# Four folds of squares of an eight-core graph block become adding DMA transfers, with new orders of the steps

## The chip, the cores and the metric

One Trainium2 chip; the kernel runs on all 8 of its cores at once. The metric is the device time in microseconds (us) of the slowest core. Each core has five engines with a queue of its own: TensorE (PE, with its weight loads as PEld), VectorE (DVE), ScalarE (ACT), GpSimd (POOL) and SyncE (SP), which issues most DMA transfers. Inside a queue the order is fixed; between queues only semaphores order the work.

## The reference

The input x has 64 rows of 128 x 512 numbers. A first graph layer compares the 512 nodes by the mean of their cosine similarities over the 64 rows, keeps the 153 most similar ones of each node, and mixes x by that graph. A second layer (language and gravity graphs) follows, each behind a residual and a layernorm. Only the first lines matter here:

```python
x_norm = xn / jnp.maximum(jnp.linalg.norm(xn, axis=-1, keepdims=True), 1e-12)
mean_sim = jnp.einsum('nbl,mbl->nm', x_norm, x_norm) / B      # xn is x transposed to (512, 64, 128)
...                                                           # top-k mask, degrees, xw, the mixing, layernorm
x = _layernorm(x + _L0_gnn_ref(x, adj, L0_gnn_bias), axis=-1)
x = _layernorm(x + _L1_gnn_ref(x, adj, ...), axis=-1)
```

## The kernel before

Every core computes the whole similarity of 512 x 512 by itself from all 64 rows (the function `similarity`, about the first half of the span) and then only its own 8 rows of the two layers (`graph_and_weights`, `layers`). The change touches `similarity` alone.

The rows of x come in pairs, u = 0 to 31, and the pairs in ten chunks of 2, 2, 4, 4, 4, 8, 8, 8, 8 and 16 rows (line 29), so that chunk 5 is pairs 8 to 11, chunk 6 pairs 12 to 15, chunk 7 pairs 16 to 19, chunk 8 pairs 20 to 23 and chunk 9 pairs 24 to 31. In the layout [128 partitions, rows of 512] a chunk goes through these steps:

- SP loads its rows into the ring `x_ring` of 32 rows (line 365), two rows per transfer. The first 16 rows load at once, those after them wait until the products `ml` are done (ring slots 16 to 23 hold the split language weights until then), and from row 30 on each waits for a step `scale`.
- ACT squares it in pieces of four rows into one of five slots of `sq` (`square`, line 410); 5.1 is the second piece of chunk 5.
- DVE folds it to one row: `add` adds a later piece onto the first (line 514), `two` halves four rows to two (line 519), `one` two rows to one (line 526). Chunks 0 and 1 are summed by PE instead.
- PE sums over partitions (`reduce`, line 634), ACT takes the root (line 417), DVE inverts it (`invert`, lines 534 and 536), ACT widens it (`widen`, line 425), PE transposes it into a PSUM bank (`expand`, line 642). `reduce` of a chunk also waits until the chunk two before it has been scaled, since both use one bank.
- For each pair DVE multiplies (`scale`, line 545), ACT rounds the result to float32r (`hi`, line 434), DVE takes what is left (`lo`, line 551), and PE adds eight groups of products for the pair (`gram`, lines 656, 660 and 663). There are four pair slots, so `hi` of pair u waits for `gram` of pair u - 4, and `scale` for `lo` of u - 4.

Beside this PE makes the product of the language weights (`ml0` to `ml3`, line 613), ACT and DVE split it (`mlhi`, `mllo`), and the first `gram` waits for that split. ACT also takes two exponentials (`exps`, lines 466 to 468), for which four small transfers behind the last load of x have to land; DVE makes the factors of the gate (`gates`, lines 572 to 584). POOL makes constants, and splits the weights v, o and g late in the stage.

What runs when is written out by hand in tables: `TENSOR_BEFORE`, `SCALAR_BEFORE`, `VECTOR_BEFORE` list the steps that an engine issues before its own step of pair u (before `gram`, `hi` and `lo`). The text calls this "slot u". `POOL_ORDER` is the order of POOL. A step `add6.1` in a table is an instruction of that engine in that place.

Of the kernel before, what the change touches and what calls it, by code (L numbers as in the profile page):

```python
# [5 lines left out]
ALU = mybir.AluOpType  # L6
# [7 lines left out]
P = 128  # L14
B, L, N = 64, 128, 512
NT = N // P
# [10 lines left out]
CHUNKS = [2, 2, 4, 4, 4, 8, 8, 8, 8, 16]  # L27
# [5 lines left out]
LOAD_ROWS, PIECE = 2, 4  # L33
LOADS = [(k, at, min(at + LOAD_ROWS, rows)) for k, rows in enumerate(CHUNKS) for at in range(0, rows, LOAD_ROWS)]
PIECES = [(k, i) for k, rows in enumerate(CHUNKS) for i in range(max(rows // PIECE, 1))]
AHEAD = 28
SQ_SLOTS, PAIR_SLOTS = 5, 4
TAIL_PAIRS = 2

TENSOR_BEFORE = {0: "warm20 ml0 ml1 ml2 reduce0 reduce1 ml3 expand0 reduce2 expand1 expand2 reduce3", 1: "reduce4",
                 2: "expand3", 4: "expand4", 5: "reduce5", 6: "expand5", 9: "reduce6", 10: "expand6", 13: "reduce7",
                 14: "expand7", 16: "reduce8", 19: "expand8", 20: "reduce9", 21: "expand9"}
SCALAR_BEFORE = {0: "wl0 wl1 wl2 wl3 square0 square1 root0 square2 root1 widen0 mlhi0 square3",
# [5 lines left out]
VECTOR_BEFORE = {0: "wlow0 wlow1 wlow2 wlow3 invert0 two2 one2 invert1 scale0 mllo0 two3 invert2 one3",  # L52
# [7 lines left out]
SUMMED_BY_TENSOR = (0, 1)  # L60
POOL_ORDER = ("vl0 vl1 vl2 ol0 ol1 ol2 ol3 vl3 gl0 gl1 gl2 gl3")

# [45 lines left out]
def steps_before(order, pair):  # L108

    steps = []  # L110
    for step in order.get(pair, "").split():
        name = step.rstrip("0123456789.")
        steps.append((name, [int(n) for n in step[len(name):].split(".") if n]))
    return steps
# [192 lines left out]
def similarity(nc, block, sem, c, banks, shared, x, adj, bias, w_lang, w_grav, w_v, w_o_t, gate, log_sigma, x_own):  # L307


    x_ring, sq, xn, xn_hi, xn_lo = (c[n] for n in ("x_ring", "sq", "xn", "xn_hi", "xn_lo"))  # L310
# [2 lines left out]
    hi_ready, lo_ready, grams_done, tile_done = (shared[n] for n in ("hi_ready", "lo_ready", "grams_done", "tile_done"))  # L313
    ml_split = shared["ml_split"]

    x_in = [sem(f"x_in{n}") for n in range(len(PIECES))]
    l_in = [sem(f"l_in{t}") for t in range(NT)]
    v_in, o_in, g_in, cleared, zeroed = sem("v_in"), sem("o_in"), sem("g_in"), sem("cleared"), sem("zeroed")
    squared, added_here, added_pool = sem("squared"), sem("added_here"), sem("added_pool")
# [8 lines left out]
    def piece_number(k, i):  # L328
        return PIECES.index((k, i))

    def squares(k, i=0):
        return sq[:, piece_number(k, i) % SQ_SLOTS, :, :]

    vector_adds = [(name, tuple(at)) for u in range(PAIRS_ALL) for name, at in steps_before(VECTOR_BEFORE, u)
                   if name in ("add", "two", "one")]
    pool_adds = [("row", tuple(at)) for name, at in steps_before({0: POOL_ORDER}, 0) if name == "row"]

    def piece_added(k, i):

        if ("add", (k, i)) in vector_adds:  # L340
            return added_here, vector_adds.index(("add", (k, i))) + 1
        return added_pool, max(n for n, (_, at) in enumerate(pool_adds) if at[:2] == (k, i)) + 1

    def row_added(k, i, r):
# [13 lines left out]
    @block.sync  # L358
    def _(sp):
        def load(n):  # L360
            k, a, b = LOADS[n]
            first = FIRST_ROW[k]
            rows = x[first:first + CHUNKS[k]].rearrange("b (p j) n -> (b p) j n", j=CHUNKS[k])
            at = first % RING_ROWS
            sp.dma_start(x_ring[:, at + a:at + b, :], rows[:, a:b, :]).then_inc(x_in[piece_number(k, a // PIECE)], 16)

        for t in range(NT):
            sp.dma_start(c["raw_l"][:, t, :], w_lang.rearrange("(t p) d -> p t d", p=P)[:, t, :]).then_inc(l_in[t], 16)
        for n, (k, a, b) in enumerate(LOADS):
            last = FIRST_ROW[k] + b  # L370
            ahead = AHEAD if k < len(CHUNKS) - 1 else RING_ROWS
            if last > ahead:

                sp.wait_ge(scaled, (last - ahead) // 2)
            elif last > RING_ROWS // 2:

                sp.wait_ge(ml_done, NT)
            load(n)
        sp.dma_start(c["adj"][:], adj).then_inc(small_in, 16)
        sp.dma_start(c["bias"][:], bias.rearrange("(p a) -> p a", a=1)).then_inc(small_in, 16)  # L380
        for name, source in (("gate", gate), ("log_sigma", log_sigma)):
            sp.dma_start(c[name][:], source.to_broadcast([P, 1])).then_inc(small_in, 16)
        sp.dma_start(c["raw_v"][:], w_v.rearrange("(t p) d -> p t d", p=P)).then_inc(v_in, 16)
        sp.dma_start(c["raw_o"][:], w_o_t.rearrange("(t p) d -> p t d", p=P)).then_inc(o_in, 16)
        for b in range(GROUP):
            sp.dma_start(c["x_sb"][:, b, :], x_own[b]).then_inc(shared["xb_in"][b], 16)

        sp.wait_ge(reduced, len(CHUNKS))
        sp.dma_start(c["raw_g"][:], w_grav.rearrange("(t p) d -> p t d", p=P)).then_inc(g_in, 16)

        sp.wait_ge(scaled, PAIRS_ALL - 2)
        for b in range(GROUP):
            sp.dma_start(c["x_next"][:, b, :], x_own[GROUP + b]).then_inc(shared["next_in"], 16)

    @block.scalar
    def _(act):
        def square(k, i=0):
            q, rows = piece_number(k, i), min(CHUNKS[k], PIECE)
            at = FIRST_ROW[k] % RING_ROWS + i * PIECE
            act.wait_ge(x_in[q], 16 * (rows // LOAD_ROWS))  # L400
            if q >= SQ_SLOTS:
                before = PIECES[q - SQ_SLOTS]
                if before[1] == 0:
                    act.wait_ge(reduced, before[0] + 1)
                else:
                    act.wait_ge(*piece_added(*before))
            elif q == SQ_SLOTS - 1:

                act.wait_ge(l_low, NT)
            nc.scalar.activation(sq[:, q % SQ_SLOTS, 0:rows, :], x_ring[:, at:at + rows, :], ACT.Square  # L410
                                 ).then_inc(squared, 1)
# [67 lines left out]
    @block.gpsimd  # L479
    def _(pool):  # L480
        def row(k, i, r):
            pool.wait_ge(squared, piece_number(k, i) + 1)
            if i > 1:
                pool.wait_ge(*row_added(k, i - 1, r))
            nc.gpsimd.tensor_tensor(squares(k)[:, r, :], squares(k)[:, r, :], squares(k, i)[:, r, :], ALU.add
                                    ).then_inc(added_pool, 1)

        def v_part(t):
            pool.wait_ge(v_high, t + 1)
            nc.gpsimd.tensor_tensor(c["v_lo"][:, t, :], c["raw_v"][:, t, :], c["v_hi"][:, t, :].bitcast(F32),  # L490
                                    ALU.subtract).then_inc(shared["v_split"], 1)

        def o_part(t):
            pool.wait_ge(o_high, t + 1)
            nc.gpsimd.tensor_tensor(c["o_lo"][:, t, :], c["raw_o"][:, t, :], c["o_hi"][:, t, :].bitcast(F32),
                                    ALU.subtract).then_inc(shared["o_split"], 1)

        def g_part(t):
            pool.wait_ge(g_high, t + 1)
            nc.gpsimd.tensor_tensor(c["g_lo"][:, t, :], c["raw_g"][:, t, :], c["g_hi"][:, t, :].bitcast(F32),  # L500
                                    ALU.subtract).then_inc(shared["g_split"], 1)

        make_constants(nc, pool, c, cleared, filled)
        work = {"row": row, "vl": v_part, "ol": o_part, "gl": g_part}
        for name, at in steps_before({0: POOL_ORDER}, 0):
            work[name](*at)

# [1348 lines left out]
```

## Time and profile before

| | us |
|---|---|
| median of 3 runs (lowest, highest) | 287.95 (287.6, 288.01) |
| the profiled execution | 287.79 |
| span of its slowest core, core 5 | 285.8 |
| spans of the eight cores | 282.4 to 285.8 |
| PE busy in the span | 268.9 (94%) |
| DVE busy | 220.0 (77%) |
| ACT busy | 161.0 (56%) |
| POOL busy | 52.3 (18%) |

The page gives the busy time of every engine, the granted clock of TensorE in each slice of the span, the transfers, and the chain of work that ended last. Matmuls overlap, so a busy PE says that work is queued without a break. The profiled execution is 2.0 us longer than its span, and 0.16 us shorter than the median.

### The profile page before, as it was taken

To read this page: it belongs to the slowest core of one execution; us is meant where nothing else is said; L and a number is where in the kernel's file an instruction comes from. 1 tells how busy PE (TensorE), PEld (TensorE's weight loads), DVE (VectorE), ACT (ScalarE), POOL (GpSimd) and SP (SyncE) were. 2 spreads that over 40 slices of the span, in tenths; PEclk is the share of its full clock that TensorE was granted. 3 is DMA by queue.
4 is the path that set the end of the run, shared out by engine and by line. 5 is a ranking of instruction groups with operands and counts; after the bars stand their busy time and mean duration, and the time that the engine had idled before them with its cause. 6 is when DMAs were issued, how large, how long until landed. Compare 5 with 4: busy or idle time off the path is not lost.

```text
span 285.8 us, 4103 instructions; the slowest of 8 cores (282.4 to 285.8 us)
## 1 busy us (share of the span) xinstructions
PE 268.9 (94%) x1496; PEld 228.9 (80%) x1496; DVE 220.0 (77%) x379; ACT 161.0 (56%) x263; POOL 52.3 (18%) x66
## 2 busy tenths in 40 slices
PE   8994899999999989999999999998999999999991
PEld 2893788988889778888878998786888987987870
DVE  2136979999999999999379759378987174697984
ACT  4365887576648636862159944006446233746764
POOL 5000000000000001999001236700000020121310
PEclk9975589999999999999999999999999999999998
DMA  7996984279557504022000000014000000000033
GB/s 148 300 285 201 215 322 143 82 183 311 169 156 250 193 0 149 0 80 69 0 1 3 0 3 2 0 30 117 3 0 2 0 0 0 3 0 0 19 131 147
DMA packets 10246, 26.56 MB, mean 93 GB/s; under 512 B 1392, under 2 KB 1520, under 8 KB 10224
## 3 DMA queue, kind: packets, MB, share of 16 engines
q1 hardware_dynamic: 10224, 26.29, 30.5%
q8 instruction: 12, 0.20, 0.3%
q14 instruction: 10, 0.08, 0.1%
HBM read 24.18 MB, written 2.10 MB: 92 GB/s over the span
## 4 chain that ended last, share of the span: by engine, by line
PE 56%; DVE 27%; issue 10%; ACT 5%; DVEq 0%; ACTq 0%
PE bank L656 10%; PE bank L1280 8%; PE bank L1278 8%; PE bank L1279 8%; DVE xn L545 6%; PE bank L663 5%; DVE xn_lo L551 4%; DVE sq L514 4%; PE bank L613 3%; PE bank L634 3%; PE bank L599 3%; DVE sq L519 2%; ACT signs L876 2%; DVE stats L1605 2%; PE bank L660 1%
## 5 line engine op out<-in xcount | busy, mean ns | idle before, releaser
L656 PE MATMUL bank<-xn_lo,xn_hi 128*128 128x512 f32 x256 | 96.0, 406 | 1.7 <-DVE xn_lo L551 1.7
L663 PE MATMUL bank<-xn_hi 128*128 128x256 f32 x256 | 72.4, 283 | 0.0
L656 PEld LDWEIGHTS bank<-xn_lo,xn_hi 128*128 128x128 f32 x256 | 49.0, 191 | 10.2 <-DVE xn_lo L551 2.1
L663 PEld LDWEIGHTS bank<-xn_hi 128*128 128x128 f32 x256 | 49.1, 192 | 2.8
L434 ACT ACTIVATE xn_hi<-xn 128x1024 fp32r<-128x1024 f32 x32 | 33.7, 1057 | 28.5 <-DVE xn L545 22.8
L545 DVE TENSOR_TENSOR xn<-x_ring,bank 128x1024 f32<-128x1024 f32 x32 | 38.2, 1213 | 4.5 <-PE bank L642 4.5
L551 DVE TENSOR_TENSOR xn_lo<-xn,xn_hi 128x1024 fp32r<-128x1024 f32 x32 | 40.4, 1271 | 0.0
L410 ACT ACTIVATE sq<-x_ring 128x2048 f32<-128x2048 f32 (+1 forms) x17 | 30.6, 1807 | 2.0 <-DMA x_ring<-in_x 1.9
L490 POOL TENSOR_TENSOR v_lo<-raw_v,v_hi 128x512 fp32r<-128x512 f32 x4 | 7.6, 1930 | 107.9 <-ACT v_hi L451 107.9
L660 PE MATMUL bank<-xn_hi 128*128 128x256 f32 x64 | 18.2, 284 | 0.0
L634 PEld LDWEIGHTS bank<-rows,sq 128*128 128x128 f32 x96 | 13.5, 218 | 3.7 <-issue 3.4
L514 DVE TENSOR_TENSOR sq<-sq 128x2048 f32<-128x2048 f32 x7 | 16.0, 2285 | 0.0
L634 PE MATMUL bank<-rows,sq 128*128 128x2 f32 (+3 forms) x96 | 13.3, 268 | 2.6 <-DVE xn L545 2.6
L1630 DVE TENSOR_TENSOR t_lo<-bank,t_hi 128x512 fp32r<-128x512 f32 x16 | 10.7, 682 | 6.5 <-ACT t_hi L1431 6.5
L1431 ACT ACTIVATE t_hi<-bank 128x512 fp32r<-128x512 f32 x16 | 9.3, 594 | 10.2 <-PE bank L1280 10.1
L1405 ACT ACTIVATE sd<-moments,eps 128x1 f32<-128x1 f32 x16 | 4.7, 296 | 18.0 <-DVE moments L1608 17.7
L1278 PE MATMUL bank<-vo_hi,xw_hi 128*128 128x512 f32 x32 | 12.9, 403 | 0.0
L1280 PE MATMUL bank<-vo_hi,xw_lo 128*128 128x512 f32 x32 | 12.5, 392 | 0.0
L660 PEld LDWEIGHTS bank<-xn_hi 128*128 128x128 f32 x64 | 12.5, 195 | 0.0
L1279 PE MATMUL bank<-vo_lo,xw_hi 128*128 128x512 f32 x32 | 12.5, 390 | 0.0
L519 DVE TENSOR_TENSOR sq<-sq 128x1024 f32<-128x1024 f32 x8 | 9.8, 1219 | 1.4 <-ACT sq L410 1.4
L1579 DVE TENSOR_TENSOR y<-bank,column 128x512 f32<-128x512 f32 x8 | 5.3, 690 | 6.5 <-PE bank L851 6.5
(252 smaller groups left out, 613.2 us busy)
## 6 DMA issues: line engine op xcount, KB each, us to landing
x_ring<-in_x SPq DMA_DIRECT2D x32, 512.0 KB, 7.8
x_sb<-in_x_own SPq DMA_DIRECT2D x8, 256.0 KB, 6.5
out<-raw_o SPq DMA_DIRECT2D x8, 256.0 KB, 2.0
raw_l<-in_L_gnn_W_lang SPq DMA_DIRECT2D x4, 256.0 KB, 3.9
raw_v<-in_L_gnn_W_V SPq DMA_DIRECT2D x1, 1024.0 KB, 9.4
raw_o<-in_L_gnn_W_O SPq DMA_DIRECT2D x1, 1024.0 KB, 11.7
raw_g<-in_L_gnn_W_grav SPq DMA_DIRECT2D x1, 1024.0 KB, 5.5
x_next<-in_x_own SPq DMA_DIRECT2D x4, 256.0 KB, 3.4
```

The costliest lines, as they stand in the source:

```text
L410: nc.scalar.activation(sq[:, q % SQ_SLOTS, 0:rows, :], x_ring[:, at:at + rows, :], ACT.Square).then_inc(squared, 1)
L434: nc.scalar.activation(xn_hi[:, s, :, :], xn[:, s, :, :], ACT.Copy).then_inc(hi_ready, 1)
L514: nc.vector.tensor_tensor(squares(k), squares(k), squares(k, i), ALU.add).then_inc(added_here, 1)
L545: nc.vector.tensor_tensor(xn[:, u % PAIR_SLOTS, :, :], x_ring[:, at:at + 2, :], norm_bank(k)[:, None, :].to_broadcast([P, 2, N]), ALU.mult ...
L551: nc.vector.tensor_tensor(xn_lo[:, s, :, :], xn[:, s, :, :], xn_hi[:, s, :, :].bitcast(F32), ALU.subtract).then_inc(lo_ready, 1)
L634: last = nc.tensor.matmul(norm_bank(k)[:, t * rows:(t + 1) * rows], squares(k)[:, j, tile_cols(t)], c[f"rows{rows}"][:], start=(j == 0), s ...
L656: nc.tensor.matmul(banks[t][:], left, xn_lo[:, s, j, :], start=first, stop=last_row and t > 0, skip_group_check=True)
L660: nc.tensor.matmul(banks[0][:, a * P:(b + 1) * P], left, xn_hi[:, s, j, a * P:(b + 1) * P], start=False, stop=last_row, skip_group_check=True)
L663: return nc.tensor.matmul(hh(banks, t).rearrange("p (m n) -> p m n", n=P), left, blocks[:, a:b + 1:b - a, :], start=False, stop=last_row, ...
L1278: nc.tensor.matmul(out_ap, lh, rh, start=first, stop=False)
L1279: nc.tensor.matmul(out_ap, lh, rl, start=False, stop=False)
L1280: return nc.tensor.matmul(out_ap, ll, rh, start=False, stop=last)
```

## The change

Four of the seven steps `add` (6.1, 7.1, 8.1 and 9.1) leave the queue of VectorE. Each becomes one DMA transfer with an adding write, from one slot of `sq` into another (4 rows of 512 floats on 128 partitions, 1 MB), issued by GpSimd as soon as the piece is squared; a semaphore of its own (`landed`) tells when it is complete, and `two` of the chunk (for 9.1 `add9.2`) waits for it. The semaphores of the loads of x are shared by pieces ten apart, which makes room for the new ones. The loads of the language weights stay ahead of those of x (`LOADS_BEFORE_W = 0`). All four orders are new.

```diff
+X_SEMS = 10
+LOADS_BEFORE_W = 0
...
-TENSOR_BEFORE = {0: "warm20 ml0 ml1 ml2 reduce0 reduce1 ml3 expand0 reduce2 expand1 expand2 reduce3", 1: "reduce4",
-                 2: "expand3", 4: "expand4", 5: "reduce5", 6: "expand5", 9: "reduce6", 10: "expand6", 13: "reduce7",
-                 14: "expand7", 16: "reduce8", 19: "expand8", 20: "reduce9", 21: "expand9"}
-SCALAR_BEFORE = {0: "wl0 wl1 wl2 wl3 square0 square1 root0 square2 root1 widen0 mlhi0 square3",
-                 1: "root2 square4 widen1 widen2 mlhi1 mlhi2 mlhi3", 2: "square5.0", 3: "root3 square5.1 widen3",
-                 4: "root4 square6.0 square6.1", 6: "widen4 square7.0", 7: "root5 square7.1 widen5", 11: "square8.0",
-                 12: "root6 square8.1 widen6", 13: "square9.0", 16: "root7 square9.1 widen7", 17: "square9.2",
-                 18: "exps square9.3", 20: "root8 widen8", 22: "root9 widen9", 24: "vh0 vh1 vh2 vh3", 25: "oh0",
...
-VECTOR_BEFORE = {0: "wlow0 wlow1 wlow2 wlow3 invert0 two2 one2 invert1 scale0 mllo0 two3 invert2 one3",
-                 1: "two4 mllo1 mllo2 scale1 mllo3 scale2 scale3 one4", 2: "invert3", 3: "add5.1",
-                 4: "scale4 scale5 two5 invert4 one5", 6: "scale6 add6.1", 7: "invert5 two6 scale7 scale8",
-                 8: "scale9 scale10", 9: "one6", 10: "scale11", 11: "add7.1 invert6",
-                 12: "two7 scale12 one7 scale13", 13: "scale14", 15: "scale15 add8.1 invert7",
-                 16: "two8 scale16 one8 scale17", 17: "add9.1", 18: "scale18 scale19 add9.2", 19: "add9.3 invert8",
...
+TENSOR_BEFORE = {0: "warm20 ml0 ml1 reduce0 ml2 ml3 reduce1 expand0 reduce2 expand1", 1: "reduce3 expand2",
+                 2: "reduce4", 3: "expand3", 5: "expand4 reduce5", 6: "expand5", 9: "reduce6", 10: "expand6",
+                 11: "reduce7", 14: "expand7", 15: "reduce8", 18: "expand8", 21: "reduce9", 22: "expand9"}
+SCALAR_BEFORE = {0: "wl0 wl1 wl2 wl3 square0 square1 root0 square2 widen0 mlhi0 mlhi1 mlhi2 mlhi3 root1 square3",
+                 1: "root2 widen1 square4 square5.0", 2: "widen2 square5.1 root3", 3: "square6.0",
+                 4: "widen3 square6.1 root4", 5: "square7.0", 6: "widen4 root5", 7: "widen5 square7.1",
+                 9: "square8.0", 12: "root6 square8.1 widen6 square9.0", 14: "square9.1 root7",
+                 16: "widen7 square9.2 exps", 19: "root8 square9.3 widen8", 23: "root9",
+                 24: "widen9 vh0 oh0 vh1 vh2 vh3", 25: "oh1 oh2 oh3", 28: "gh0 gh1 gh2 gh3"}
+VECTOR_BEFORE = {0: "wlow0 wlow1 wlow2 wlow3 invert0 two2 one2 mllo0 mllo1 mllo2 scale0 mllo3 invert1 two3 invert2",
+                 1: "one3 scale1 two4", 2: "one4 scale2 scale3", 3: "invert3 add5.1", 4: "scale4 two5",
+                 5: "scale5 invert4 one5", 6: "scale6 invert5 scale7", 7: "scale8", 8: "scale9", 9: "two6",
+                 10: "one6 scale10 scale11", 11: "invert6", 12: "two7 one7 scale12 scale13 scale14",
+                 13: "scale15 invert7", 16: "two8 one8 scale16 scale17 scale18", 18: "invert8", 19: "scale19 gates",
+                 20: "add9.2 scale20 scale21", 22: "add9.3 two9 one9 scale22 scale23 invert9", 24: "scale24 scale25",
+                 25: "scale26 scale27", 28: "scale28 scale29", 29: "scale30", 30: "scale31"}
...
-POOL_ORDER = ("vl0 vl1 vl2 ol0 ol1 ol2 ol3 vl3 gl0 gl1 gl2 gl3")
+POOL_ORDER = ("acc6.1 acc7.1 acc8.1 acc9.1 vl0 vl1 ol0 ol1 ol2 ol3 vl2 gl0 vl3 gl1 gl2 gl3")
...
+            loads = sum(min(CHUNKS[c_], PIECE) // LOAD_ROWS for c_, _ in PIECES[q % X_SEMS:q + 1:X_SEMS])
+            act.wait_ge(x_in[q % X_SEMS], 16 * loads)
...
+        def accumulate(k, i):
+
+            pool.wait_ge(squared, piece_number(k, i) + 1)
+            if i > 1:
+                pool.wait_ge(*piece_added(k, i - 1))
+            nc.gpsimd.dma_start(squares(k), squares(k, i), accum_op=ALU.add).then_inc(landed[k, i], 16)
```

## Rows read from the trace of the kernel before

**Rows 1.** Stretches of core 5: busy us of each engine, PE clock, DMA share, GB/s.

```profile
18.00:20.00 2.00, 2.00 (x9) 2.00 (x10) 1.81 (x2) 1.23 (x5) 0.00 (x0) 0.50 1.00 317
20.00:40.00 20.00, 14.78 (x66) 12.90 (x66) 16.68 (x27) 14.52 (x21) 0.00 (x0) 0.55 0.85 246
80.00:100.00 20.00, 19.23 (x120) 16.78 (x119) 19.96 (x17) 14.13 (x16) 0.00 (x0) 1.00 0.61 205
```

**Rows 2.** Waits of PE from 33 to 146 us: total us, times, longest.

```profile
PE bank L656 <- DVE xn_lo L551: 1.7, 2, 1.1
PE bank L642 <- ACT inv_wide L425: 0.2, 1, 0.2
```

**Rows 3.** Timeline of DVE in a stretch where it never pauses.

```profile
62.94 0.68 DVE L526 TENSOR_TENSOR sq<-sq 128x512 f32<-128x512 f32 x1
63.54 1.22 DVE L551 TENSOR_TENSOR xn_lo<-xn,xn_hi 128x1024 fp32r<-128x1024 f32 x1
64.67 1.21 DVE L545 TENSOR_TENSOR xn<-x_ring,bank 128x1024 f32<-128x1024 f32 x1
...
66.94 2.28 DVE L514 TENSOR_TENSOR sq<-sq 128x2048 f32<-128x2048 f32 x1
69.14 0.34 DVE L534 RECIPROCAL inv<-root 128x32 f32<-128x32 f32 x1
```

**Rows 4.** Timeline of PE at the start: start us, us, instruction, idle before it.

```profile
8.27 0.41 PE L613 MATMUL bank<-l_hi 128*128 128x128 f32 x1
...
14.19 3.93 PE L634 MATMUL bank<-rows,sq 128*128 128x2 f32 x32
...
24.11 1.84 PE L634 MATMUL bank<-rows,sq 128*128 128x4 f32 x8 [1.40 <-DVE xn L545]
28.54 1.97 PE L642 MATMUL bank<-ident,inv_wide 128*128 128x128 f32 x8 [2.59 <-ACT inv_wide L425]
31.74 1.84 PE L634 MATMUL bank<-rows,sq 128*128 128x4 f32 x8 [1.23 <-DVE xn L545]
...
33.78 0.78 PE L656 MATMUL bank<-xn_lo,xn_hi 128*128 128x512 f32 x1
```

**Rows 5.** Timeline of ACT: the squares of chunk 2, and the exponentials' first table load.

```profile
16.14 1.90 ACT L410 ACTIVATE sq<-x_ring 128x2048 f32<-128x2048 f32 x1
...
90.53 1.28 ACT L466 ACT_TABLE_LOAD   x1
```

**Rows 6.** Timeline of PE later: one reduce, one pair, one expand.

```profile
38.74 0.95 PE L634 MATMUL bank<-rows,sq 128*128 128x4 f32 x8
...
107.47 0.49 PE L656 MATMUL bank<-xn_lo,xn_hi 128*128 128x512 f32 x1 [1.05 <-DVE xn_lo L551]
...
110.58 0.60 PE L642 MATMUL bank<-ident,inv_wide 128*128 128x128 f32 x4
```

**Rows 7.** Timeline of DVE: the first step of the gate's factors.

```profile
129.93 1.32 DVE L572 TENSOR_SCALAR mask<-ident 128x128 f32<-128x128 f32 x1
```

**Rows 8.** DMA issues: engine, count, KB each, us from issue to landing.

```profile
raw_o<-in_L_gnn_W_O SPq DMA_DIRECT2D x1, 1024.0 KB, 11.7
raw_g<-in_L_gnn_W_grav SPq DMA_DIRECT2D x1, 1024.0 KB, 5.5
log_sigma<-in_L_gnn_log_sigma SPq DMA_DIRECT2D x1, 0.5 KB, 7.1
```

**Rows 9.** Timeline of SP: the issue of the last small load.

```profile
82.51 0.58 SPq L382 DMA_DIRECT2D log_sigma<-in_L_gnn_log_sigma  x1
```

**Rows 10.** Stretch of core 4, columns as in rows 1.

```profile
16.00:18.00 2.00, 2.00 (x16) 1.96 (x17) 0.94 (x1) 1.78 (x4) 0.00 (x0) 1.00 1.04 315
```

**Rows 11.** Timeline of PE on core 4, just ahead of its first pair.

```profile
29.42 0.59 PE L648 MATMUL bank<-self_b,ident_b 128*128 128x128 bf16 x4
```

**Rows 12.** POOL by line: busy us, mean ns of one, idle before.

```profile
L495 POOL TENSOR_TENSOR o_lo<-raw_o,o_hi 128x512 fp32r<-128x512 f32 x4 | 8.1, 2055 | 0.0
L1551 POOL TENSOR_TENSOR ml_lo<-y,ml_hi 128x512 fp32r<-128x512 f32 x3 | 3.9, 1297 | 7.8 <-ACT ml_hi L1447 7.8
```

More of the change, by code:

```diff
@@ L314, in similarity @@
     ml_split = shared["ml_split"]
-    x_in = [sem(f"x_in{n}") for n in range(len(PIECES))]
+    x_in = [sem(f"x_in{n}") for n in range(X_SEMS)]
     l_in = [sem(f"l_in{t}") for t in range(NT)]
@@ L336, in similarity @@
     pool_adds = [("row", tuple(at)) for name, at in steps_before({0: POOL_ORDER}, 0) if name == "row"]
+    landed = {tuple(at): sem(f"landed{at[0]}_{at[1]}") for name, at in steps_before({0: POOL_ORDER}, 0) if name == "acc"}
     def piece_added(k, i):
@@ L341, in piece_added @@
             return added_here, vector_adds.index(("add", (k, i))) + 1
+        if (k, i) in landed:
+            return landed[k, i], 16
         return added_pool, max(n for n, (_, at) in enumerate(pool_adds) if at[:2] == (k, i)) + 1
@@ L364, in load @@
             at = first % RING_ROWS
-            sp.dma_start(x_ring[:, at + a:at + b, :], rows[:, a:b, :]).then_inc(x_in[piece_number(k, a // PIECE)], 16)
-        for t in range(NT):
-            sp.dma_start(c["raw_l"][:, t, :], w_lang.rearrange("(t p) d -> p t d", p=P)[:, t, :]).then_inc(l_in[t], 16)
+            sp.dma_start(x_ring[:, at + a:at + b, :], rows[:, a:b, :]).then_inc(x_in[piece_number(k, a // PIECE) % X_SEMS], 16)
         for n, (k, a, b) in enumerate(LOADS):
+            if n == LOADS_BEFORE_W:
+                for t in range(NT):
+                    sp.dma_start(c["raw_l"][:, t, :], w_lang.rearrange("(t p) d -> p t d", p=P)[:, t, :]
+                                 ).then_inc(l_in[t], 16)
             last = FIRST_ROW[k] + b
@@ L399, in square @@
             at = FIRST_ROW[k] % RING_ROWS + i * PIECE
-            act.wait_ge(x_in[q], 16 * (rows // LOAD_ROWS))
+            loads = sum(min(CHUNKS[c_], PIECE) // LOAD_ROWS for c_, _ in PIECES[q % X_SEMS:q + 1:X_SEMS])
+            act.wait_ge(x_in[q % X_SEMS], 16 * loads)
             if q >= SQ_SLOTS:
@@ L503, in _ @@
         make_constants(nc, pool, c, cleared, filled)
-        work = {"row": row, "vl": v_part, "ol": o_part, "gl": g_part}
+        work = {"row": row, "acc": accumulate, "vl": v_part, "ol": o_part, "gl": g_part}
         for name, at in steps_before({0: POOL_ORDER}, 0):
```

3 rows, old and new, of tables (SCALAR_BEFORE, VECTOR_BEFORE) are left out of this document.

## The prediction

> **What bounds the kernel now.** I read the stretches of the span first. From 80 to 100 us VectorE is busy for 19.96 of 20 us and TensorE for 19.23, both without a hole one could see [rows 1]. Which of the two is the bound is told by TensorE's waits: after its first pair it waits only 1.7 us for `lo` and 0.2 us for `widen`, up to the end of the stage [rows 2]. So VectorE is full and yet almost nobody waits for it. Four folds fewer are 4 x 2.20 us = 8.8 us of its time (a fold starts at 66.94, the next step at 69.14 [rows 3]), but by themselves they can return no more than those 1.9 us.
>
> The large loss lies ahead of the first pair. The timeline of TensorE at the start shows three holes (1.40, 2.59 and 1.23 us) between short steps, a granted clock of 0.50 (the lower level of 1.2 GHz) from 18 us on, and the first product of pair 0 at 33.78 us only [rows 1, 4]. In those 20 us it is busy for 14.78, much of it at the low clock [rows 1]. The new orders act there, and that is where I look for the gain.
>
> **The start.** Before, `expand2` (half of the eight at 28.54) and `reduce3` (31.74) run ahead of pair 0, and each waits for a step of VectorE or ScalarE [rows 4]. In the new order both come behind pair 0, and `ml2`, `ml3` fill the place between the two first reduces. The new chain, step by step: `ml0`, `ml1` and `ml2` take from 8.27 to 14.19 us, 1.97 each, and the two reduces of 16 products behind them 3.93, so 1.97 each too [rows 4]. The new order has one reduce and one more `ml` by the same time: `reduce0`, `ml2` and `ml3` end at 14.19 + 1.97 + 1.97 = 18.1 us. Then `reduce1`: 16 products, 2.0 us at the high clock or twice 1.84 = 3.7 us at the low one [rows 4]; I take the low one, since a reduce and idle time stood ahead of the fall before: 21.8. `expand0` 0.9 (half of 1.97 less the overlap): 22.7. `scale0` 1.2: 23.9 [rows 3]. From there two branches run to pair 0. TensorE and ScalarE: `reduce2` 1.84, root 0.2, `widen1` 0.6, `expand1` 1.0: 27.5. VectorE: `mllo3` (half of a 1.13 us step), `invert1` 0.5, `two3` 1.13, `invert2` 0.5, `lo0` 1.2: 27.8 [rows 3, 4]. ScalarE's squares of chunk 2 began at 16.14 without waiting for a load, so they end by 18.04, ahead of this chain [rows 5]. Pair 0 thus starts at about **27.8 instead of 33.8: -6.0 us**. With `reduce1` at the high clock it is 1.7 us more.
>
> What moves behind pair 0 must be paid there: `reduce3` 0.8 and `expand2` 0.4 at the high clock, **+1.2** (0.95 and 0.60 us less their overlaps [rows 6]). Then the first chunks have to feed TensorE. A chunk of two pairs costs VectorE 4 x 1.13 + 1.13 + 0.6 + 0.5 = 6.8 us [rows 3] and TensorE 2 x 3.1 + 1.2 = 7.4 (a pair from 107.47 to 110.58 [rows 6]), so TensorE just stays the bound, but the loop reduce, root, invert, widen, expand is now in sight of it. Between 0 and 2 us; I take **+0.8**, the nearest thing being a 1.05 us wait [rows 6].
>
> **The folds.** In chunks of four pairs VectorE's load falls from 8 x 1.13 + 2.2 + 2.2 = 13.4 us to 11.2, against 4 x 3.1 + 1.2 = 13.6 of TensorE [rows 3, 6]. The waits [rows 2] should go: **-1.9**. Two new ones come: `root6` is queued in slot 12 of ScalarE, behind `hi11`, while TensorE wants `expand6` ahead of pair 10, and `square8.1` (1.9 us [rows 5]) stands between `root6` and `widen6`: about **+0.7**. `add9.2`, `add9.3` and `gates` now follow each other in slots 19 to 22; the first step of `gates`, of 128 columns, took 1.32 us beside POOL's work [rows 7]; POOL has none then in the new order, and VectorE has 13.6 - 11.2 = 2.4 us to spare in each chunk, so I put nothing for it.
>
> **The transfers.** No row shows an adding transfer or one that POOL issues. A plain one of 1 MB landed after 5.5 us alone and 11.7 us behind another [rows 8]; the adding one reads two streams, so I bound it by 5.5 and 2 x 11.7 = 23.4 us and take 9, nearer to the lone one, as the DMA engines are loaded to 0.61 [rows 1]. From `square7.1` (slot 7) to `two7` (slot 12) lie five pairs of 3.1 us less about one pair of VectorE's lead, 12 us; the others have as much (8.1: slots 12 to 16) or more. VectorE leads by one pair more, so TensorE feels it from about 15 us. At 9 us the transfers cost **0**. Issuing costs VectorE nothing, and behind the waits in POOL's queue stand only `vl0` and its fellows, whose inputs come in slot 24; nobody waits. SP issues no more than before. The shared semaphores cost nothing, as a piece ten further on is loaded long after, and the language weights stay ahead of x.
>
> **The small loads.** `exps` moves from slot 18 to 16 and the last load of x from slot 15 to 13: the same three slots. Before, the last small load was issued at 82.51, landed 7.1 us later at 89.6, and `exps` began at 90.53 [rows 5, 8, 9]: a margin of 0.9 us. Now `accumulate` 9.1 runs at the same time. Between 0 and 3 us; I take **+0.5**.
>
> **Sum:** -6.0 + 1.2 + 0.8 - 1.9 + 0.7 + 0.5 = **-4.7 us**. The stages after the similarity are untouched and move as one. The profiled execution of 287.79 becomes 283.1; from the median, 0.16 us higher, 283.2. Forecast: **283.2 us**. Its own range is 281.5 (`reduce1` at the high clock, 1.7 less) to 286 (feeding at 2, small loads at 2 more).
>
> **The rivals.**
> 1. *The transfers are slow (ends slower).* Place: `two7` and `two8` on VectorE. Every us beyond 15 reaches TensorE, and it decides from 15 + 4.7 = 19.7 us. At the upper bound of 23.4 the sum is -4.7 + 8.4 = +3.7: 291.7. For it: two streams and loads of x beside them. Against: 5.5 us for a lone megabyte [rows 8]. Chance 0.11.
> 2. *VectorE keeps POOL from starting the transfers (slower too).* POOL and VectorE hinder each other: a subtraction on POOL takes 2.05 us beside VectorE's `lo` and 1.30 us elsewhere [rows 12], and a step of 128 columns on VectorE 1.32 us beside it [rows 7]. VectorE is full for the whole stretch [rows 1]. If POOL could start a transfer only once VectorE stops, VectorE would stop at the step that wants it, for the whole 9 us, of which TensorE's lead covers 3: 4 x 6 = +24, 307. Chance 0.03, as POOL's work was slowed and not stopped. The Trainium skill has such a rule, page "SBUF — State Buffer", section "SBUF: two separate sides": descriptors made on GpSimd wait while VectorE copies through the ports that the two share. Its section "Who interferes with whom" excepts `tensor_tensor`, the form of VectorE's folds, `scale` and `lo`; no run here shows either yet.
> 3. *The clock falls earlier.* On core 4 the clock was still 1.00 from 16 to 18 us, and its first pair came some 4 us earlier than on core 5 (the step at 29.42 is the last before it, against 33.78 [rows 4, 10, 11]), so cores differ, and the slowest sets the time. If on one core `reduce0` is enough for a fall, `ml3`, `reduce1` and all behind it run at half speed: 3 us of the 6.0 are lost. 286.2. Chance 0.12.
> 4. *The small loads or the loads of x are delayed* by adding transfers on the same DMA engines: `exps` waits, and `hi16` behind it on ScalarE, then `lo16`, then pair 16; or `square7.1` with `hi7` behind it. 3 us: 286. Chance 0.12.
> 5. *The change does not do what it says*: TensorE starts sooner but starves. If reduce, root, invert, widen and expand (2.5 us) don't overlap with VectorE's 6.8 us, chunks 2 to 4 take 9.3 instead of 7.4 us each: 5.7 us, and the kernel is back at 287.9. Chance 0.10.
>
> **How the numbers follow.** Chances: forecast 0.52, rivals 0.11, 0.03, 0.12, 0.12, 0.10. This kernel can be told from no change from about 0.2% or 0.6 us on. Faster: 0.52 + 0.12 + 0.12 and a fifth of rival 5 = 0.78. Same: most of the rest of rival 5, 0.07. Slower: rivals 1 and 2 and a last bit of rival 5, 0.15. The range goes from 280.0 (high clock for `reduce1`, no feeding losses) to 287.4, leaving out rivals 1 and 2 and what of rival 5 ends higher.
>
> **What would show it.** In the new profile: pair 0 at 26 to 28 us; no hole longer than 0.7 us in TensorE after it; landings of the four transfers under 12 us, and no wait of VectorE for them; `exps` without a wait. Wrong if VectorE waits for a transfer in `two` or `add`, or if TensorE waits for `lo` in the first eight pairs for more than 2 us.

## The result and the profile after

The changed kernel takes 295.92 us (median, 294.73 to 296.38) against 287.91 before: a ratio of 1.0274, interval 1.0242 to 1.0306. It is 8 us slower where 283.2 was forecast, and outside the range. Some executions ran some cores at a lower clock all through; the comparisons leave them out, so that e9, e10 and e15 rest on one execution each and e11 on the spans of four cores.

Pair 0 starts early, as forecast. The timeline of TensorE on the slowest core, core 0, shows the first and the last product of the stage:

```profile
26.67 0.77 PE L670 MATMUL bank<-xn_lo,xn_hi 128*128 128x512 f32 x1
...
152.70 0.28 PE L677 MATMUL bank<-xn_hi 128*128 128x256 f32 x1
```

Pair 0 starts at 26.67 instead of 33.78 [rows 4], 7.1 us sooner. But the stage's last product, which stood at 144.80 on core 5 before, comes at 152.70. Behind it nothing changed: 293.8 - 152.7 = 141.1 us to the end of the span, 285.8 - 144.8 = 141.0 before. So the stage lost 7.1 + 7.9 = 15.0 us between its first and last product. The waits of TensorE from its first pair on and those of ScalarE (total us, times, longest) say where:

```profile
PE bank L670 <- DVE xn_lo L565: 11.5, 3, 8.4
PE bank L656 <- ACT inv_wide L432: 0.5, 1, 0.5
...
ACT sq L417 <- DMA x_ring<-in_x: 16.6, 10, 3.5
ACT scal L473 <- DMA log_sigma<-in_L_gnn_log_sigma: 8.7, 1, 8.7
```

The first row answers to the 1.7 us in [rows 2]. Before, ScalarE's squares waited 1.9 us for loads of x in the whole stage, and the exponentials not at all. The largest hole can be followed from engine to engine in the timelines of ACT, DVE and PE:

```profile
84.13 1.92 ACT L417 ACTIVATE sq<-x_ring 128x2048 f32<-128x2048 f32 x1 [3.50 <-DMA x_ring<-in_x]
86.07 1.28 ACT L473 ACT_TABLE_LOAD   x1
96.01 0.20 ACT L473 ACTIVATE scal<-gate 128x1 f32<-128x1 f32 x1 [8.66 <-DMA log_sigma<-in_L_gnn_log_sigma]
...
97.73 2.93 ACT L441 ACTIVATE xn_hi<-xn 128x1024 fp32r<-128x1024 f32 x3
...
98.80 2.36 DVE L565 TENSOR_TENSOR xn_lo<-xn,xn_hi 128x1024 fp32r<-128x1024 f32 x2 [10.61 <-ACT xn_hi L441]
...
100.08 0.80 PE L670 MATMUL bank<-xn_lo,xn_hi 128*128 128x512 f32 x1 [8.42 <-DVE xn_lo L565]
```

`exps` stands in ScalarE's queue ahead of `hi16`; while it waits for 512 bytes, `hi16`, then `lo16`, then pair 16 stand still. A second hole of TensorE, 2.6 us near 56 us, has the same form with a load of x: `square7.1` waits for it, with `hi7` and `lo7` behind it.

```profile
54.15 1.91 ACT L417 ACTIVATE sq<-x_ring 128x2048 f32<-128x2048 f32 x1 [3.04 <-DMA x_ring<-in_x]
```

What is behind the late bytes is seen in the DMA issues (KB each, median us to landing) and the queues (packets, MB, share of 16 engines over the span):

```profile
q1 hardware_dynamic: 10224, 26.29, 29.9%
q0 software_dynamic: 576, 4.19, 6.9%
...
x_ring<-in_x SPq DMA_DIRECT2D x32, 512.0 KB, 10.0
sq<-sq POOLq DMA_DIRECT2D x4, 1024.0 KB, 11.5
...
log_sigma<-in_L_gnn_log_sigma SPq DMA_DIRECT2D x1, 0.5 KB, 16.2
```

The transfers landed after 8.4 to 12.2 us, and VectorE never waited for one on any core. But `log_sigma` took 16.2 us instead of 7.1 [rows 8] and a load of x 10.0 instead of 7.8. 6.9% of 293.8 us is 20.3 us of all 16 DMA engines, 5.1 us for each transfer. The engines had little more room than that. Stretches of before that were not shown (columns as in [rows 1]):

```profile
40.00:60.00 20.00, 20.00 (x128) 17.90 (x127) 17.70 (x19) 13.79 (x12) 0.00 (x0) 1.00 0.42 120
60.00:80.00 20.00, 19.85 (x124) 17.46 (x122) 19.97 (x20) 12.63 (x11) 0.00 (x0) 1.00 0.79 236
```

and the stretches of after, core 0:

```profile
20.00:40.00 20.00, 16.86 (x99) 14.79 (x99) 17.38 (x27) 16.24 (x18) 0.00 (x0) 0.83 0.96 267
40.00:60.00 20.00, 16.97 (x101) 14.51 (x100) 15.71 (x18) 13.18 (x14) 1.90 (x2) 0.97 0.84 209
60.00:80.00 20.00, 19.53 (x117) 17.24 (x116) 17.94 (x21) 13.25 (x14) 1.71 (x2) 0.94 1.00 262
80.00:100.00 20.00, 11.66 (x74) 10.20 (x72) 8.73 (x9) 7.79 (x11) 0.00 (x0) 0.91 0.88 265
100.00:120.00 20.00, 19.72 (x111) 17.34 (x112) 19.45 (x25) 7.65 (x10) 0.00 (x0) 0.92 0.07 16
```

With the two of [rows 1], before used 20 x (0.85 + 0.42 + 0.79 + 0.61) = 53.4 of the 80 us from 20 to 100. Adding 20.3 gives 73.7; after shows 20 x (0.96 + 0.84 + 1.00 + 0.88) = 73.6. The transfers take most of the 26.6 us that were free, and the loads that fall beside one come late. How late is seen in the packets of 84 to 88 us, while the fourth transfer (issued at 78.43) is under way: of after, and then of before.

```profile
q0 software_dynamic: 92, 0.75, 90.3%
q1 hardware_dynamic: 99, 0.23, 16.2%
```

```profile
q1 hardware_dynamic: 642, 0.44, 44.3%
```

Beside 92 packets of the transfer, which take 90.3% x 4 us x 16 / 92 = 0.63 us each, the loads move 99 packets and 0.23 MB in 4 us, where they moved 642 and 0.44 MB before. Three of the four small loads have one number for each of the 128 partitions, so they are short in bytes but not in pieces. That the number of pieces makes the wait was not tried by itself.

The same view of the stage as a whole, from the first to the last product of TensorE, of before and then of after:

```profile
33.78:144.80 111.02, 109.02 (x659) 96.24 (x656) 102.35 (x105) 67.66 (x76) 22.70 (x12) 0.98 0.44 140
```

```profile
26.67:152.70 126.03, 113.90 (x671) 100.25 (x668) 98.92 (x105) 69.93 (x78) 27.47 (x16) 0.94 0.59 167
...
91.60:100.00 8.40, 0.06 (x1) 0.00 (x0) 1.20 (x2) 3.96 (x7) 0.00 (x0) 0.78 0.86 319
```

Of the 15.0 us, 126.03 - 113.90 less 111.02 - 109.02 = 10.1 are idle time of TensorE. The other 4.9 are busy time: 1.2 for the moved steps, as forecast, and about 3.7 are left for the clock. Its rows agree: 0.06 x 126.03 - 0.02 x 111.02 = 5.3 us of full-speed time more than before, of which 0.22 x 8.40 = 1.8 fall into the hole itself and cost nothing.

### The profile page after: what moved, and what is told of

Its sections match the earlier page's. It is cut to its first block, busy times and chain, and to the rows that moved or that the text cites. A ratio compares the mean times of both kernels' runs of the same rounds, so it can differ in the third digit from the quotient of the medians.

```text
span 293.8 us, 4103 instructions; the slowest of 8 cores (286.5 to 293.8 us)
## 1 busy us (share of the span) xinstructions
PE 268.2 (91%) x1496; PEld 228.3 (78%) x1496; DVE 212.7 (72%) x375; ACT 160.1 (55%) x263; POOL 57.1 (19%) x70
## 4 chain that ended last, share of the span: by engine, by line
PE 48%; DVE 18%; DMA 16%; ACT 8%; issue 7%; SPq 2%; DVEq 0%; ACTq 0%
DMA x_ring<-in_x 10%; PE bank L670 10%; PE bank L1294 8%; PE bank L1292 8%; PE bank L1293 8%; DMA log_sigma<-in_L_gnn_log_sigma 5%; PE bank L677 5%; DVE xn L559 3%; DVE xn_lo L565 2%; ACT signs L890 2%; DVE sq L533 2%; DVE stats L1619 2%; DVE sq L528 2%; PE bank L674 1%; PE bank L1312 1%
## 5 line engine op out<-in xcount | busy, mean ns | idle before, releaser
L670 PE MATMUL bank<-xn_lo,xn_hi 128*128 128x512 f32 x256 | 99.1, 416 | 11.5 <-DVE xn_lo L565 11.5
L677 PE MATMUL bank<-xn_hi 128*128 128x256 f32 x256 | 73.8, 288 | 0.0
L670 PEld LDWEIGHTS bank<-xn_lo,xn_hi 128*128 128x128 f32 x256 | 50.5, 197 | 21.0 <-DVE xn_lo L565 12.6
L565 DVE TENSOR_TENSOR xn_lo<-xn,xn_hi 128x1024 fp32r<-128x1024 f32 x32 | 41.8, 1326 | 16.1 <-ACT xn_hi L441 16.1
L677 PEld LDWEIGHTS bank<-xn_hi 128*128 128x128 f32 x256 | 50.5, 197 | 3.0
L674 PE MATMUL bank<-xn_hi 128*128 128x256 f32 x64 | 18.5, 289 | 0.0
L500 POOL DMA_DIRECT2D sq<-sq x4 | 3.6, 902 | 70.3 <-ACT sq L417 70.3
L1445 ACT ACTIVATE t_hi<-bank 128x512 fp32r<-128x512 f32 x16 | 9.3, 592 | 10.3 <-PE bank L1294 10.2
L1419 ACT ACTIVATE sd<-moments,eps 128x1 f32<-128x1 f32 x16 | 4.7, 295 | 17.9 <-DVE moments L1622 17.7
L648 PEld LDWEIGHTS bank<-rows,sq 128*128 128x128 f32 x96 | 11.6, 191 | 3.6 <-issue 2.8
L648 PE MATMUL bank<-rows,sq 128*128 128x2 f32 (+3 forms) x96 | 11.6, 248 | 2.4 <-DVE xn L559 1.7
L674 PEld LDWEIGHTS bank<-xn_hi 128*128 128x128 f32 x64 | 12.8, 201 | 0.0
L1571 POOL TENSOR_TENSOR on_diag_g<-raw_o,ident 128x512 f32<-128x512 f32 x1 | 1.8, 1802 | 43.5 <-ACT raw_o L1451 43.5
## 6 DMA issues: line engine op xcount, KB each, us to landing
sq<-sq POOLq DMA_DIRECT2D x4, 1024.0 KB, 11.5
```

Source lines behind the costliest of these rows:

```text
L565: nc.vector.tensor_tensor(xn_lo[:, s, :, :], xn[:, s, :, :], xn_hi[:, s, :, :].bitcast(F32), ALU.subtract).then_inc(lo_ready, 1)
L648: last = nc.tensor.matmul(norm_bank(k)[:, t * rows:(t + 1) * rows], squares(k)[:, j, tile_cols(t)], c[f"rows{rows}"][:], start=(j == 0), s ...
L670: nc.tensor.matmul(banks[t][:], left, xn_lo[:, s, j, :], start=first, stop=last_row and t > 0, skip_group_check=True)
L674: nc.tensor.matmul(banks[0][:, a * P:(b + 1) * P], left, xn_hi[:, s, j, a * P:(b + 1) * P], start=False, stop=last_row, skip_group_check=True)
L677: return nc.tensor.matmul(hh(banks, t).rearrange("p (m n) -> p m n", n=P), left, blocks[:, a:b + 1:b - a, :], start=False, stop=last_row, ...
```

## Experiments

Three theories. A: the transfers fill the DMA engines, so that small loads and loads of x land late. B: the new orders starve TensorE by themselves. C: the clock, fallen, makes the loss by itself, without long waits. A fourth (D) came up later: VectorE, full as it is, takes back what the start gives.

**Transfers or orders.** In e3 the orders are new and the four folds back on VectorE:

```diff
-9: "two6"   12: "two7 ...   16: "two8 ...
+9: "add6.1 two6"   12: "add7.1 two7 ...   16: "add8.1 two8 ...   17: "add9.1"
-POOL_ORDER = ("acc6.1 acc7.1 acc8.1 acc9.1 vl0 ...
+POOL_ORDER = ("vl0 ...
```

> The new orders with the four folds back on VectorE (6.1, 7.1 and 8.1 just ahead of the step two of their chunk, 9.1 in slot 17), and no transfer by GpSimd. Theory A: no waits for late loads; TensorE starts early as in the changed kernel, and VectorE's 8.8 us more cost 0 to 4 us: 281 to 285 us, faster than before. Rival B: 290 us or more. Rival C: 290 us or more.

Measured, as a ratio to before: 1.017 (1.0133 to 1.0207), 292 us, so A's 281 to 285 missed. No row of a transfer is left, yet TensorE waits: 3.3 us for `lo` in five pieces and 3.2 for folded squares. So the orders need the relief of VectorE. In e4 the orders are the old ones, with the four folds as transfers:

```diff
-6: "scale6 add6.1"   11: "add7.1 invert6"   15: "scale15 add8.1 invert7"   17: "add9.1"
+6: "scale6"          11: "invert6"          15: "scale15 invert7"
+POOL_ORDER = ("acc6.1 acc7.1 acc8.1 acc9.1 vl0 ...
```

> The old orders with the four folds as adding transfers, and nothing else of the change. Theory A: the loads behind the transfers come late here too; the exponentials in slot 18 wait for 3 us or more, and the time is 289 to 293 us. Rival B: the old orders have no starving place, 286 to 288 us. Rival C: the start is the old one, so the clock is as before: 286 to 288 us.

Measured: 1.023 (1.0206 to 1.0255), 294.5 us, the size that A wanted but not its way: the exponentials waited on no core. Here the form of rival 1 does occur, at `add9.2` and on every core; VectorE on core 2, behind the transfer issued at 86.06:

```profile
100.86 2.29 DVE L527 TENSOR_TENSOR sq<-sq 128x2048 f32<-128x2048 f32 x1 [4.94 <-DMA sq<-sq]
```

**The stage without transfers.** In e5 each transfer is a small write of POOL, in e8 a plain copy:

```diff
-            nc.gpsimd.dma_start(squares(k), squares(k, i), accum_op=ALU.add).then_inc(landed[k, i], 16)
+            nc.gpsimd.memset(c["exp_idle"][:], 0.0).then_inc(landed[k, i], 1)          # e5
+            nc.gpsimd.dma_start(squares(k), squares(k, i)).then_inc(landed[k, i], 16)  # e8
```

> The changed kernel without its four adding transfers: GpSimd sets one small column in place of each, so the second pieces of chunks 6 to 9 (9.1 of chunk 9) are left out of the norms. Theory A (the transfers fill the DMA engines, so that the small loads and the loads of x land late): the exponentials wait under 3 us instead of 8.7, ScalarE waits for x under 6 us instead of 16.6, and the time is 281 to 285 us. Rival B (the new orders starve TensorE by themselves): 289 us or more, with waits in the same places.

> The changed kernel with plain copies in place of the adding transfers (the second pieces overwrite the first and the sums are left out). It measures what the adding costs the DMA engines: an adding packet of 8192 bytes occupies its engine for 0.63 us. If the adding doubles it, a plain one takes 0.32 us, the loads behind it wait half as long, and the exponentials wait 4 to 6 us instead of 8.7. If all the cost is in the transfer itself, the packet and the waits stay as they are.

Both whole times (near 400 us) stand for other work behind the stage (80 pairs of top-k steps on VectorE that after does not run, 104 us), so only the stage is read. Its last product comes at 137.3 to 142.5 us over the cores in e5 and at 138.3 to 146.6 in e8, against 141.4 to 144.8 before and 145.4 to 152.7 after. On the slowest core the orders without transfers gain 2.3 us, the adding transfers cost 10.2 on top and plain copies 4.1. So B falls as the main cause. It is not nothing, though: in e5 the exponentials still wait 1.4 to 4.6 us over the cores, where under 3 was expected, and ScalarE waits 5.4 to 11.3 us for x. TensorE hardly feels it: its waits from 25 us on are 2.2 to 4.5 us, against 8.8 to 14.2 in after. In e8 the exponentials wait 3.5 to 7.3 us. The queue row of e8's page, over a span of 394.0 us:

```profile
q0 software_dynamic: 576, 4.19, 2.5%
```

2.5% of 394.0 is 9.9 us for the same bytes: an adding transfer holds the engines 20.3 / 9.9 = 2.1 times as long as a copy.

**The small loads sooner.** In e2 the four small loads are issued ahead of the ninth load of x, in e6 ahead of the 19th:

```diff
+            if n == 18:          # 8 in e2
+                sp.dma_start(c["adj"][:], adj).then_inc(small_in, 16)
+                ...              # bias, gate, log_sigma; no longer behind the loop
```

> The changed kernel with the four small loads issued ahead of the ninth load of x instead of behind the last one. Theory A: the wait of the exponentials (8.7 us) and most of TensorE's longest wait (8.4 us) go, the waits of ScalarE for x stay at over 10 us: 285 to 289 us. If the small loads are the whole of it: 281 to 284 us. Rival B: the exponentials do not wait, so the orders are mended: also 281 to 284. Rival C: no change, 294 to 296 us.

> The changed kernel with its four small loads issued ahead of the nineteenth load of x (after 40 us, where the DMA engines have a pause) instead of behind the last. Theory A: no wait of the exponentials; the waits for x behind the transfers stay, 10 us or more of ScalarE, 2 to 4 us of TensorE: 285 to 288 us on the slowest core. If the late loads of x cost nothing: 281 to 284.

Measured: 1.0042 (1.0022 to 1.0062) and 1.0078 (1.0028 to 1.0129); e6, at 290.2 us, is above the 285 to 288 that A gave it. The wait of `exps` is gone in both. What stays are late loads of x: ScalarE on the slowest cores waits 18.8 us for them in e2 and 17.9 in e6; TensorE there, from its first pair on, waits 5.5 us for `widen` in e2, and 4.5 for `lo` and 2.5 for `widen` in e6.

**GpSimd adds by itself.** e7 is e6 with sixteen additions of one row each on POOL (`row6.1.0` to `row9.1.3` in `POOL_ORDER`) for the four transfers.

> The same, and GpSimd adds the four pieces itself, row by row (16 additions of 128 x 512), instead of by transfers: the DMA engines and VectorE are both free of the folds. Theory A: no late loads; an addition takes GpSimd 1.3 to 2.1 us, a piece 5 to 8, within the 12 us that there are: 281 to 285 us, faster than before. Rival: VectorE and GpSimd hinder each other, VectorE's steps beside it get longer by 0.1 us or more each, and TensorE waits for lo: 287 or more.

Measured: 1.0197 (1.0155 to 1.0239). No transfer competes with the loads any more, and it is still slower than before: POOL is no way out. Its rival expectation holds. VectorE from 40 to 100 us on core 3 (busy us, mean ns):

```profile
L566 DVE TENSOR_TENSOR xn_lo<-xn,xn_hi 128x1024 fp32r<-128x1024 f32 x17 | 26.3, 1563 | 0.8 <-ACT xn_hi L442 0.8
L560 DVE TENSOR_TENSOR xn<-x_ring,bank 128x1024 f32<-128x1024 f32 x16 | 19.0, 1210 | 0.0
```

A `lo`, which took 1.22 us [rows 3], takes 1.56 beside POOL's additions, a `two` 1.76 instead of 1.22; `scale` is as before. That gives back 5.8 us in `lo` and 2.2 in `two`, most of the 8.8 us of the four folds, and VectorE is busy for 58.95 of the 60 us.

**The start alone.** e9 has the new order of the first slots, the old one from slot 4 on (`widen3` in slot 3), and all folds on VectorE.

> The new orders of the first four slots alone; from slot 4 on the old orders, the four folds on VectorE, no transfers. Theory A (the start's gain is real and the transfers' pressure on the DMA engines eats it): first product of pair 0 at 25.7 to 27 us, the last of the stage 3 to 4 us ahead of the kernel before (138 to 141), 283.5 to 285. Rival D (VectorE is full from the first pair on, so TensorE, started earlier, only waits for it): the same first product, holes of 3 to 5 us of TensorE between 40 and 110 us, waits for lo and for squares, the stage's end where it was, 286.5 to 288.

Measured: 286.46 us, against 287.01 to 287.89 of before. Core 0 has its first product at 25.83, 7 us sooner; VectorE is then busy for 58.82 of the 60 us from 40 to 100, and TensorE waits in small pieces:

```profile
PE bank L671 <- DVE xn_lo L566: 2.8, 4, 1.0
PE bank L657 <- ACT inv_wide L433: 2.1, 2, 1.4
```

A start that is 7 us sooner is worth about 1 us while VectorE is full: rival D.

**Half the transfers, and loads sooner.** e10 is e6 with `add6.1` and `add8.1` back on VectorE. e11 is e6 with one number changed:

```diff
-AHEAD = 28
+AHEAD = 32
```

A load of x waits until so many rows less have been scaled; 32 rows, the whole ring, lets it start two pairs sooner.

> The changed kernel with the small loads ahead of the 19th load of x, and two of the four transfers (6.1 and 8.1) as folds of VectorE again. Theory A: each transfer takes some 5 us of all DMA engines, so with half of them ScalarE's waits for x fall from 16 to 18 us to below 8 us and the hole of TensorE near 56 us goes; VectorE gets 4.4 us back to do, which TensorE feels little: 285 to 288. Theory B (the orders starve TensorE): holes of 4 to 6 us stay, with VectorE's folds ahead of them, 289 to 291.

> The changed kernel with the small loads ahead of the 19th load of x, and each load of x issued two pairs (some 6 us) sooner, as the ring of 32 rows allows. If the loads of x come late because they are issued late into a full queue: ScalarE's waits for x shrink from 16 to 18 us to below 5, the holes near 56 and 69 us go, 284 to 287. If the DMA engines have no room at all between 20 and 100 us, issuing sooner changes nothing (waits within 3 us of 16 to 18, 288 to 291).

e10: 285.91 us, within what A gave. ScalarE's wait for x is 4.8 to 10.3 us on cores 2, 3, 6 and 7 of its profile, against 12.7 to 18.4 in e6; A wanted it below 8. e11 gave no time that can be compared (its ratio was 1.0422), but cores 2, 3, 6 and 7 of its profile had spans of 278.3 to 283.1 us, against 282.4 to 285.8 before. So e12 repeats it, e13 has the earlier loads without the earlier small loads, and e14 is before with the earlier loads:

> The kernel of e11_x_earlier once more (small loads ahead of the 19th load of x, and each load of x issued two pairs sooner), since that comparison was disturbed; its undisturbed cores had spans of 277 to 283 us. Theory A (the harm is only that loads come late behind the transfers, and leaves with an earlier issue): 283 to 285.5, faster than before by 0.8 to 1.7%. Rival (the prediction's sum was wrong in its gains too, nothing beyond no change is to be had): 286.5 to 288.5.

> The changed kernel with one number altered: each load of x is issued two pairs sooner; the small loads stay behind the last load of x, whose issue comes some 6 us sooner with it. If the late issue of loads is the whole cause: ScalarE's wait for the small loads shrinks from 8.7 us to below 3, no hole of TensorE over 2 us, 284 to 286. If the small loads suffer from their many short pieces rather than from the time of their issue: the hole near 90 us stays at 4 to 8 us, 289 to 294.

> Control: the kernel before with the same number altered (each load of x issued two pairs sooner), no transfers. Theory A: its loads of x were in time already, nothing is gained, within 0.4% of the kernel before (287 to 289). If the earlier issue is a gain of its own, with no bond to the transfers: 284 to 286.5.

| loads of x | small loads behind x | small loads in the middle |
|---|---|---|
| as changed | 1.0274 (after) | 1.0078 (e6) |
| two pairs sooner | 1.0137, 1.0089 to 1.0186 (e13) | **0.9886**, 0.9866 to 0.9907 (e12) |

The control e14 is at 0.9998 (0.9989 to 1.0007): before, its loads were in time. The two repairs together take back 3.9%, 11 us, and e12 beats both kernels, at 0.9886 x 287.75 = 284.5 us, within A's 283 to 285.5. Its waits of TensorE (from its first pair on) and ScalarE on the slowest core, core 7, and the stage's last product there:

```profile
PE bank L649 <- DVE sq L541: 1.5, 1, 1.5
...
PE bank L671 <- DVE xn_lo L566: 0.4, 1, 0.4
PE bank L657 <- ACT inv_wide L433: 0.4, 1, 0.4
...
ACT sq L418 <- DMA x_ring<-in_x: 10.8, 8, 4.2
...
141.37 0.28 PE L678 MATMUL bank<-xn_hi 128*128 128x256 f32 x1
```

The transfers are as long as they were (median landing 10.8 us, 7.2% of the 16 engines). They only no longer stand ahead of what TensorE needs next. ScalarE still waits 10.8 us for x, and as long (10.9) in e15, which has no transfers: its wait alone is no measure of the loss. In e13 the small loads kept their place behind the last load of x and still met the fourth transfer, though SP issued the last one at 75.36, 4.5 us sooner than in after: the fourth transfer was issued sooner too, at 72.42 instead of 78.43. ACT and PE on its slowest core, core 7:

```profile
93.07 0.20 ACT L473 ACTIVATE scal<-gate 128x1 f32<-128x1 f32 x1 [10.27 <-DMA log_sigma<-in_L_gnn_log_sigma]
...
97.14 0.80 PE L670 MATMUL bank<-xn_lo,xn_hi 128*128 128x512 f32 x1 [10.46 <-DVE xn_lo L565]
```

The hole and the time are those of the second branch of its expectation: an issue that is only somewhat sooner doesn't help the small loads.

**Do the transfers earn anything?** e15 is e12 with the four folds back on VectorE.

> The kernel of e12_x_small with the four folds back on VectorE (loads of x sooner, small loads sooner, new orders, no transfers). Theory A (the transfers do give their 8.8 us of VectorE back once the loads are in time): without them VectorE is the bound again, holes of TensorE of 5 to 7 us for squares and lo, 287 to 291, slower than e12 by 1 to 2%. Rival (with loads in time the start alone makes the gain, and the transfers add nothing): within 0.4% of e12, 284 to 286.

Measured: 292.12 us in its profile, above A's 287 to 291, against 284.44 in e12's. The waits of TensorE:

```profile
PE bank L657 <- ACT inv_wide L433: 3.2, 3, 1.6
PE bank L649 <- DVE sq L541: 3.1, 2, 2.2
PE bank L671 <- DVE xn_lo L566: 2.5, 4, 1.0
```

So with loads in time and in these orders the four transfers give 7.7 us. Without them VectorE is the bound again. The new orders are made for the transfers, though: against e9, which has the old orders from slot 4 on and no transfer, e12 is 2.0 us faster.

## Why the prediction was wrong

**The start** (-6.0): right in place; 7.1 us on the slowest cores, pair 0 at 25.7 to 26.7 over all cores, just within or below the 26 to 28 that was to be seen. The size is in part luck. The chain took the high clock for `ml2` and `ml3` and the low one for `reduce1`, and on core 0 it was the other way round: the clock was 0.53 from 16 to 18 us, under `ml2` and `ml3`, and `reduce1` took 1.84 us instead of 3.7. The two misses differ by the 1.1 us that pair 0 came ahead of 27.8.

```profile
16.00:18.00 2.00, 2.00 (x10) 2.00 (x9) 0.00 (x0) 1.59 (x1) 0.00 (x0) 0.53 1.08 291
...
18.73 1.84 PE L648 MATMUL bank<-rows,sq 128*128 128x2 f32 x16
```

**The folds** (-1.9): the mechanism was right, but start and folds were summed as if they stood apart. e9 has the start alone and gets about 1 us, where the sum's first three terms say -4.0; e15 against e12 puts the folds at 7.7 us. While VectorE is full an earlier start becomes waits, so the gain needs both. Put together they come close: e12, with the loads in time, ends 3.3 us below before, where the sum said 4.7.

**The transfers** ("At 9 us the transfers **cost 0**"): the step that failed. That VectorE would not wait for one was right, and their landing (median 11.5 us, longest 12.2) near what was named (9 in the sum, under 12 as the sign). But they were priced by who waits for them, and not by who shares the engines with them. The load of the engines was taken from one stretch, 0.61; the four stretches from 20 to 100 us leave 26.6 of 80 us free, and the transfers take 20.3, just where loads are due. What was put at 0 cost 10.2 us on the slowest core (e5 against after), small loads included.

**The small loads** ("Between 0 and 3 us; I take +0.5"): the second failed term, for the same reason. It was bounded without a row of a small load behind an adding transfer; the wait became 8.7 us and the hole 8.4. Counting the same three slots between the last load and `exps` was not enough either: in e5, without any transfer, `exps` waits 1.4 to 4.6 us. The margin of 0.9 us that the prediction itself worked out was to be read as a warning, since one transfer in front takes 5.1 us.

**Rival 4** named this mechanism with both its chains, by `exps` down to pair 16 and by `square7.1`, but for one meeting of 3 us and at a chance of 0.12. It was 11 us by the table of the two repairs. **Rival 1** is not what happened: its place, `two7` and `two8`, never waited; only e4, with the old orders, shows a wait for a transfer, at `add9.2`. **Rival 2** falls: POOL took 0.86 us to issue each of the later transfers and they landed in 11.5 us, while VectorE was busy for 17.94 of the 20 us from 60 to 80. That agrees with the exception in the Trainium skill, page "SBUF — State Buffer", section "Who interferes with whom". **Rival 3**: its early fall did come on core 0 (0.53 from 16 to 18 us), but the clock was back at 1.00 from 18 to 24 us, and no core had its first pair later than 26.7. What the clock lost more than before stands at the two holes, where TensorE stood idle and the clock went to 0.50 behind it (from 60 to 62 us and from 98 to 102). Stretches of after, core 0:

```profile
56.00:64.00 8.00, 5.68 (x24) 4.97 (x25) 6.96 (x7) 4.82 (x5) 0.86 (x1) 0.79 1.01 259
64.00:90.00 26.00, 25.53 (x164) 22.73 (x163) 21.47 (x23) 16.09 (x15) 1.71 (x2) 1.00 0.99 260
90.00:104.00 14.00, 5.58 (x26) 4.66 (x25) 5.17 (x7) 7.08 (x11) 0.00 (x0) 0.76 0.63 230
```

0.21 x 8 + 0.24 x 14 = 5.0 of the 5.3 us. In e12, without the holes, the mean granted clock of the cores is 0.973 to 0.985, in after 0.950 to 0.977. So C is a consequence of the holes and not the cause, as far as these rows show.

**Rival 5** is half right: the orders do starve TensorE if VectorE keeps its folds (e3), but hardly in the form of the change (e5). Its price was summed wrongly, too: 5.7 us on top of -4.7 end near 289 and not at 287.9.

**What is not settled**: no run parted the clock from the holes, so its 3.5 us or so are worked out and not shown. e9, e10 and e15 rest on one execution each, and e12 is compared with e9 and e15 across chips.

## What to carry to other kernels

Price a transfer by what it takes from its DMA engines as well as by its landing: sum the free share of the engines over every stretch in which it may run, subtract its engine time, and look which loads are due there. Small loads behind big ones need their margin checked against a whole transfer in front. And an earlier start is worth little by itself (about 1 of 7 us here) where another engine has no idle time left: cost it together with what relieves that engine.

## What was not expected of the hardware

An adding transfer of 1 MB took 5.1 us of all 16 DMA engines, a plain copy 9.9 / 4 = 2.5. The Trainium skill, page "Collectives: The Full Stack", section "The bandwidth ceiling: the fold count and why AG ≠ RS ≠ AR", has the reason for reductions between cores: an add reads two sources, so each byte delivered costs twice the reads. The ratio of 2.1 here agrees with it.

The issuer is held up too. SP's timeline in after has

```profile
81.41 7.24 SPq L390 DMA_DIRECT2D raw_o<-in_L_gnn_W_O  x1
```

where the same issue took 0.52 us before. Between 80 and 100 us the DMA engines are at 0.88, so a queue that takes no more is the likely cause, though no run tried it; what stands behind such an issue starts later still.

With POOL idle beside it, the first step of `gates` took 0.22 us, where it took 1.32 before [rows 7].
